# Moving the low part of turned queries ahead of the rows' normalisation, and a later switch to turned queries

## What was changed

In `half_0` of VectorE the low part of the turned queries of half h+1 comes directly after the second inverse sums, ahead of `norm_rows`, `conditions`, `transpose_inputs` and `residual`. The first turned half is 7 and not 6, so half 6 is made in plain form; the turned form begins in batch 2 (`switch`), at the end of its second half. Batch 1 follows batch 0's order: it normalises the rows of batch 3 in its second half, and makes the modulated rows of batch 2 after the first block transpose of its first half; batch 2 makes those of batch 3 in its first half and those of batch 4 in its second. SyncE, GpSimd and ScalarE lists of batches 1 and 2 are reordered to match, and the splitting of WQ by GpSimd is spread over batches 1 and 2.

```diff
-TURNED = (6, 2 * NB - 3)
+TURNED = (7, 2 * NB - 3)
 # SyncE
+            def batch_1():
                 load_rows(3)
+                move_probs(1, 0)
+                load_residual(0)
+                store_inputs(3)
+                load_rows(4)
+                move_probs(1, 1)
-            def batch(n, stored=True, rows=True, second=False, last=False, ahead=False):
-                if ahead:
+            def batch(n, stored=True, rows=True, switch=False, last=False, ahead=False):
+                if ahead and not switch:
                     store_queries(2 * n + 2, 0)
 # GpSimd
                 kv_lo(2, 0)
+                keep_probs(1, 0)
                 norms(3)
-                keep_probs(1, 0)
+                for k in range(KD):
+                    queries_split(0, k)
                 load_inputs(pool, 3)
-                for H in range(2):
-                    for k in range(KD):
-                        queries_split(H, k)
+            def batch_2():
+                keep_probs(1, 1)
+                norms(4)
+                kv_lo(3, 1)
+                rstd(3, 1, v_mv3, p_ve3, p_rs3, 1)
+                keep_probs(2, 0)
+                load_inputs(pool, 4)
+                for k in range(KD):
+                    queries_split(1, k)
 # ScalarE: kv_hi(b + 1) of batches 1 and 2 after the last normalise of half_0
-            batch(1, 1, second=True)
-            batch(2, 0, ahead=True)
+            batch(1, 1, early_on=True)
+            batch(2, 0, early_on=True)
 # VectorE, half_0
                 inverse_sums(h, 0)
-                if first or second:
+                if first or switch:
                     modulate(b + 1, 1 - par)
-                if norm and not first:
+                if steady:
                     norm_stats(b + 2)
                 if ahead:
                     q_turn(h + 2)
                 inverse_sums(h, 1)
-                if norm and not first:
+                if turned:
+                    q_lo_turned(h + 1, 1)
+                if steady:
                     norm_rows(b + 2)
                     conditions(b + 2)
                     transpose_inputs(b + 2)
                 if not first and not second:
                     residual(b - 2)
-                if turned:
-                    q_lo_turned(h + 1, 1)
-                for p in range(HP):
+                transpose_blocks(h, 0, 0)
+                if second:
+                    modulate(b + 1, 1 - par)
+                for p in (1, 2, 3):
                     transpose_blocks(h, 0, p)
 # VectorE, half_1
-                if first:
+                if first or second:
                     norm_stats(b + 2)
...
-                if first:
+                if first or second:
                     norm_rows(b + 2)
...
-                if first:
+                if first or second:
                     conditions(b + 2)
                     transpose_inputs(b + 2)
-                if norm and not first:
+                elif norm:
                     modulate(b + 2, par)
                 if ahead:
                     q_turn(h + 2)
                 if not final:
                     for p in (2, 3):
                         transpose_blocks(h, 1, p)
+                if switch:
+                    q_turn(h + 2)
 # TensorE, half_1
                 for tile in range(2):
                     v_unit(h, 1, par, tile, final=final)
+                if switch:
+                    q_turned(h + 2, b + 1, 1, 1 - par)
...
-            batch(2, 0, ahead=True)
+            batch(2, 0, switch=True)
```

More of the change, by code:

```diff
@@ L428, in batch @@
                 load_residual(n - 1)
-                if not second:
-                    store_sum(n - 2)
+                store_sum(n - 2)
                 if ahead:
@@ L466, in _ @@
             sp.wait_ge(p_const, 4)
-            batch(1, second=True)
+            batch_1()
             clear_rows(1)
-            with sp.Fori(2, NB - 3) as n:
+            batch(2, switch=True, ahead=True)
+            clear_rows(2)
+            with sp.Fori(3, NB - 3) as n:
                 batch(n, ahead=True)
@@ L633, in _ @@
             batch_1()
-            batch(2, 0, turned=False)
+            batch_2()
             with pool.Fori(0, LOOPS - 1) as i:
@@ L744, in tail_hi, with half_0 @@
                 tokens_hi(act, XT, PS[:, TOK_LAST[n], :], 2 * n, 2).then_inc(a_xth, 1)
-            def half_0(b, par, first=False, second=False, last=False, turned=False):
+            def half_0(b, par, early_on=False, first=False, last=False, turned=False):
                 h = 2 * b
@@ L750, in half_0 @@
                     q_hi(h + 1, 1)
-                if not first and not second and not last:
+                if not early_on and not last:
                     kv_hi(b + 1, 1 - par)
@@ L764, in half_0 @@
                     normalise(h, 0, p)
-                    if (first or second) and p == (1 if first else HP - 1):
+                    if early_on and p == (1 if first else HP - 1):
                         kv_hi(b + 1, 1 - par)
@@ L792, in half_1, with batch @@
                         v_all(h, 1, par, tile)
-            def batch(b, par, first=False, second=False, last=False, turned=False, ahead=False):
-                half_0(b, par, first, second, last, turned)
+            def batch(b, par, early_on=False, first=False, last=False, turned=False, ahead=False):
+                half_0(b, par, early_on, first, last, turned)
                 half_1(b, par, first, last, ahead)
@@ L822, in _ @@
                 values_hi(k)
-            batch(0, 0, first=True)
-            batch(1, 1, second=True)
-            batch(2, 0, ahead=True)
+            batch(0, 0, early_on=True, first=True)
+            batch(1, 1, early_on=True)
+            batch(2, 0, early_on=True)
             with act.Fori(0, LOOPS - 1) as i:
@@ L1001, in last_pt, with half_0 @@
                 last.then_inc(v_pt, 1)
-            def half_0(b, par, first=False, second=False, norm=True, turned=False, ahead=False):
+            def half_0(b, par, first=False, second=False, switch=False, norm=True, turned=False, ahead=False):
                 h = 2 * b
+                steady = norm and not first and not second
                 row_max(h, 0)
@@ L1024, in half_0, with half_1 @@
                     residual(b - 2)
-                if turned:
-                    q_lo_turned(h + 1, 1)
-                for p in range(HP):
+                transpose_blocks(h, 0, 0)
+                if second:
+                    modulate(b + 1, 1 - par)
+                for p in (1, 2, 3):
                     transpose_blocks(h, 0, p)
-            def half_1(b, par, first=False, second=False, final=False, norm=True, ahead=False):
+            def half_1(b, par, first=False, second=False, switch=False, final=False, norm=True, ahead=False):
                 h = 2 * b + 1
@@ L1072, in half_1, with batch @@
                         transpose_blocks(h, 1, p)
-            def batch(b, par, first=False, second=False, last=False, norm=True, turned=False, ahead=False):
-                half_0(b, par, first, second, norm, turned, ahead)
-                half_1(b, par, first, second, last, norm, ahead)
+                if switch:
+                    q_turn(h + 2)
+            def batch(b, par, first=False, second=False, switch=False, last=False, norm=True, turned=False, ahead=False):
+                half_0(b, par, first, second, switch, norm, turned, ahead)
+                half_1(b, par, first, second, switch, last, norm, ahead)
             norm_stats(0)
@@ L1169, in q_turned @@
                 if H == 0:
+                    pe.wait_ge(a_kvh, b + 1)
+                    pe.wait_ge(p_kvl, b)
+                    pe.wait_ge(v_qt, nth_turned(h) - 1)
+                else:
+                    pe.wait_ge(v_ol, h - 3)
+                if isinstance(h, int) and h == TURNED[0]:
                     pe.wait_ge(p_wql, 2 * KD)
@@ L1172, in q_turned @@
                     pe.wait_ge(p_kvl, b)
[L1173 to L1178, removed]
+                    pe.wait_ge(v_q, h)
                 kv = (KVH[par], KVL[par])
@@ L1286, in half_0, with half_1 @@
                     v_unit(h, 0, par, tile)
-            def half_1(b, par, first=False, final=False, turned=False, ahead=False):
+            def half_1(b, par, first=False, switch=False, final=False, turned=False, ahead=False):
                 h = 2 * b + 1
@@ L1304, in half_1, with batch @@
                     v_unit(h, 1, par, tile, final=final)
+                if switch:
+                    q_turned(h + 2, b + 1, 1, 1 - par)
                 if final:
                     output_projection(b - 1)
-            def batch(b, par, first=False, second=False, last=False, turned=False, ahead=False):
+            def batch(b, par, first=False, second=False, switch=False, last=False, turned=False, ahead=False):
                 half_0(b, par, first, second, turned, ahead)
-                half_1(b, par, first, last, turned, ahead)
```

(1 more changed line is left out.)

## What the kernel has to compute

```python
x_n = layer_norm(ctx, ln1_w, ln1_b)                  # 16 batches x 128 rows x 256
lat = layer_norm(layernorm(x), ln2_w, ln2_b) * (1 + cond[:, None]) + cond[:, None]
q = lat @ Wq.T                                       # 16 heads of 64
k, v = split(concat(x_n, lat, axis=rows) @ Wkv.T)    # 256 keys per batch
w = softmax(q k^T / 8);  x = x + (w v) @ Wo.T
x = x + experts(layernorm(x))                        # shared expert + 1 of 8 routed experts per row
```

## Baseline

| | |
|---|---|
| time, median of 3 | 731.17 us (730.46 to 731.64) |
| profiled execution | 730.38 us, its span 728.6 us |
| TensorE busy | 680.9 us (93%) |
| VectorE busy | 494.8 us (68%) |
| ScalarE busy | 431.3 us (59%) |
| GpSimd busy | 332.2 us (46%) |
| mean granted TensorE clock | 0.969 |

### Profiler output for the unedited kernel

One profiled execution on the slowest core, in us unless ns is written; L12 is line 12 of the kernel. 1 busy time (PEld: TensorE's weight loads), 2 busy tenths in 40 slices (PEclk: granted clock), 3 DMA queues, 4 the chain that ended last, 5 costly groups with the idle time before them and its releaser, 6 DMA issues. The chain is left out here.

```text
span 728.6 us, 17853 instructions
## 1 busy us (share of the span) xinstructions
PE 680.9 (93%) x5695; PEld 626.1 (86%) x5696; DVE 494.8 (68%) x1066; ACT 431.3 (59%) x1166; POOL 332.2 (46%) x532
## 2 busy tenths in 40 slices
PE   8887998898898898898898899999999999999997
PEld 8776987787887797787896898888889999999997
DVE  7747867877877878877878866637655677454443
ACT  4965777687787687687787786434226355222222
POOL 2836443454554554554558554106631155432333
PEclk9997999999999999999999999999999999999999
DMA  7633555556555556555555543300476999888880
GB/s 275 172 102 109 144 160 153 157 166 164 165 167 164 164 152 181 152 164 166 163 152 149 163 126 94 123 1 0 123 203 190 279 348 327 260 266 255 256 263 7
DMA packets 84464, 124.35 MB, mean 171 GB/s; under 512 B 30652, under 2 KB 47678, under 8 KB 84160
## 3 DMA queue, kind: packets, MB, share of 16 engines
q1 hardware_dynamic: 69472, 99.02, 45.0%
q0 software_dynamic: 11936, 24.68, 12.2%
q10 hardware_dynamic: 3008, 0.03, 0.3%
HBM read 70.03 MB, written 22.96 MB: 128 GB/s over the span
## 5 line engine op out<-in xcount | busy, mean ns | idle before, releaser
L1143 PE MATMUL PS<-BIG 128*128 128x256 f32 (+1 forms) x1308 | 228.4, 332 | 6.2 <-POOL BIG L509 4.4
L1143 PEld LDWEIGHTS PS<-BIG 128*128 128x128 f32 x1308 | 190.2, 192 | 31.0 <-issue 7.5
L724 ACT ACTIVATE PR<-PS,NMX 128x256 f32<-128x256 f32 x256 | 119.6, 487 | 73.9 <-DVE NMX L932 73.9
L2226 PE MATMUL PS<-XST,W 128*128 128x128 f32 x1012 | 116.7, 275 | 0.0
L2226 PEld LDWEIGHTS PS<-XST,W 128*128 128x128 f32 x1012 | 115.0, 192 | 0.1
L733 ACT ACTIVATE PR<-PR,RINV 128x256 f32<-128x256 f32 x256 | 106.1, 510 | 3.3 <-DVE RINV L939 3.3
L1220 PEld LDWEIGHTS PS<-BIG 64*128 64x128 f32 x768 | 54.2, 210 | 40.7 <-issue 34.5
L1220 PE MATMUL PS<-BIG 64*128 64x256 f32 x768 | 61.5, 313 | 28.6 <-DVE BIG L906 28.6
L944 DVE STREAM_TRANSPOSE PR<-PR 128x512 f32<-128x512 f32 x124 | 80.2, 685 | 2.0 <-ACT PR L733 0.6
L527 POOL DMA_DIRECT2D PT<-PR x128 | 64.2, 508 | 31.3 <-PE PS L1253 16.2
L932 DVE TENSOR_REDUCE NMX<-PS 128x4 f32<-128x1024 f32 x64 | 74.6, 1200 | 0.1
(11 more groups left out here) (193 smaller groups left out, 1130.7 us busy)
## 6 DMA issues: line engine op xcount, KB each, us to landing
PT<-PR SPq DMA_DIRECT2D x368, 64.0 KB, 2.5
W<-in_w SPq DMA_DIRECT2D x29, 640.0 KB
W<-in_w SPq DMA_DIRECT2D x21, 768.0 KB
PT<-PR POOLq DMA_DIRECT2D x128, 64.0 KB, 2.5
queries<-QT SPq DMA_DIRECT2D x24, 256.0 KB, 2.7
QF<-queries POOLq DMA_DIRECT2D x96, 64.0 KB, 2.3
turned<-CXN SPq DMA_DIRECT2D x15, 256.0 KB, 2.8
INT<-turned POOLq DMA_DIRECT2D x56, 64.0 KB, 2.7
```

Of the source, the lines that this page charges most:

```text
L724: last = act.activation(probs, logits, ACT.Exp, bias=NMX[:, g, own, p % 2:p % 2 + 1], accum_out=SUM[:, p, own:own + 1])
L1143: last = pe.matmul(dst, stat(s, k), mov(m, k), start=n == 0, stop=n == len(todo) - 1)
L2226: last = pe.matmul(h[:, P * c:P * (c + 1)], lhs13(W13[par], k, c), XST[par][:, :, k, :], start=k == 0, stop=k == KD - 1)
```

## On the chip

New time over old: 0.9564, so faster.

The changed kernel takes 698.62 us (median of 4, 697.79 to 699.35); the kernel before took 730.82 us beside it (median of 4, 728.41 to 731.64). The ratio is 0.9564, 95% interval 0.9539 to 0.9590: 32 us, 4.4% faster, where 27 us had been forecast (704 us, range 697 to 713).

What follows compares the result with a forecast made beforehand. TensorE has the most work but stalls once per batch; afterwards VectorE and ScalarE set the pace. 731.2 less 27.8 (loop) and 1 (start) gives 702.4, plus 1.6 for returning waits: 704 us, range 697 to 713.

Steps and rivals of the forecast that it cites:

- The wait that goes: TensorE before each batch's second logits, waiting for the turned queries' low part: 28.6 us in twelve waits, claimed to go.
- The loop's size: Batches 3 to 14, read along VectorE and ScalarE: 2.3 us a batch won, 27.8 us over twelve batches.
- waits that come back: Allowance of 1.6 us added to the summed 702.4 us, giving 704 us.
- these three waits: VectorE's for GpSimd's inverse deviation (0.53 us), ScalarE's for TensorE before the output's (0.83) and keys' (0.96) high parts.
- Who sets the pace afterwards: Steady loop after the change: VectorE and ScalarE, with TensorE waiting a little for the keys' or first queries' low part.
- The start: Batches 1 and 2: one VectorE stall removed, less extra work in batch 2; counted as 1 us gained.
- 4.6 us stall of VectorE on GpSimd: Batch 1, VectorE waiting for the inverse deviation: 4.6 us lost, part of it held not to be on the path.
- fuller batch 2: Batch 2 takes over a second modulation and a turn of the queries, costing about 1.8 us.
- The way it could have ended slower: VectorE's chain takes back the whole steady gain and batch 2 costs 3 us: 734 us; chance of slower 0.03.

## Looking back

### Why the prediction was right, and what it had mis-sized

**The main cause.** Once the low part of the turned queries is made ahead of the rows' normalisation, TensorE no longer stands still for some 2 us in each of batches 3 to 14, and its matmuls no longer run at the lower clock after that stop; this is most of the gain. The kernel got 32 us (4.4%) faster, 24.6 us of it in batches 3 to 14 and 7.4 us before batch 3, where the new order of batch 1 takes a stall off VectorE's path. With VectorE's low part of the turned queries moved up and nothing else changed, the kernel took 705.60 us against 728.44 (ratio 0.9673); with the new start and later switch and the low part left in its old place, 718.32 us (0.9861). The two ratios multiply to 0.954, the full change measured 0.9564: two separate gains that add within the noise, the first more than twice the second.

**The wait that goes.** The prediction took TensorE's wait for that low part, 28.6 us in twelve batches, to vanish, since the high part was there 3 us before VectorE came to the low part. Right: 3.4 us in three waits are left.

**The loop's size.** It read the gain along ScalarE and VectorE (0.53 + 0.83 + 0.96 us a batch), 27.8 us less 1.6 for waits that come back, so 26.2. Measured 24.6: right in size. The batch that it read was one with large waits; over all twelve batches of the trace these three waits add up to 25.2 us (5.9, 8.7 and 10.6), and none of them is left in batches 3 to 14 of the kernel after.

**What it said nothing of: TensorE's clock.** Some of the ScalarE waits that it added up were there because TensorE, once it had stood still for some 2 us, ran its next matmuls slower. In 8 of the 11 batches 3 to 13 the granted clock of the following stretch was about 0.88 and the stretch took 13.9 us; in the 3 others it was 1.00 and took 12.3 to 12.4. With 16 useless matmuls put into that wait, and VectorE's order unchanged, the kernel of before took 716.34 us against 729.62; batches 3 to 14 alone took 317.4 us in place of 330.5. So 13.1 us, over half of the loop's gain, came from the clock. The rest, some 11.5 us (317.4 us with these matmuls against 305.9 in the kernel after), came from the order. The sum was right although the forecast did not know of the clock, because the slow matmuls had left their mark in the waits that were summed: with the matmuls put in, the same three waits fell from 25.2 to 13.7 us. In that the size owes something to luck: the batch that was read was a slow one, with 2.3 us in the three waits read there, where a fast one has 0.9 to 1.0 us and would have given only 11 to 12 us for the loop.

**Who sets the pace afterwards.** It said VectorE and ScalarE, with TensorE waiting a little elsewhere. Right: 0.9 us more work on TensorE in each of twelve batches cost nothing (ratio 0.9571 against 0.9564), while two small reductions of 0.41 us each on VectorE in eleven batches made the loop 6.1 us longer; and TensorE now waits 8.8 us in eleven batches for the low part of the attention output.

**The start: the term that was mis-sized.** It counted 1 us won: a 4.6 us stall of VectorE on GpSimd, held to be only partly on the path, less 1.8 us for a fuller batch 2. Measured 7.4 us up to batch 3, and 10.4 us up to batch 2 (four other kernels with the same start gained 8.2 to 9.0 us up to batch 3). The stall was on the path as far as it was taken away: swapping two of GpSimd's operations in the kernel of before, so that the inverse deviation came ahead of a low part that waits for ScalarE, cut the stall by 3.5 us (4.59 to 1.04), brought the row maxima of batch 1's second half forward by the same 3.5 us beyond what the batch was already ahead, and the kernel to 724.86 us against 728.44. And the stall was not alone: a load of rows that came 1.9 us late and the normalisation itself stood ahead of the same row maxima; with them moved to the second half, these start at 49.07 us and not at 58.84. The fuller batch 2 does cost, 3.0 us between batch 2's and batch 3's first logits, where 1.8 us had been counted. In all, the loop was put 1.6 us too high and the start 6.4 us too low; the latter is why the kernel came out 5 us faster than forecast. The later switch alone is no loss (726.41 us against 728.44).

**The way it could have ended slower**, at 734 us with VectorE's chain taking back the whole gain, did not come about: VectorE's list did bind, but the work moved up filled a wait, and the three waits along it went.

### What to carry to other kernels

A short wait of TensorE that comes back in every round of a loop can cost a second time, because the matmuls behind it may run at the lower clock (here 1.5 us a round in most rounds, after waits of some 2 us); compare the granted clock and the length of equal stretches before sizing its removal, and a filler of constant matmuls shows how much of a gain is clock. In an engine's list, put what another engine waits for ahead of work that is only due later, and read a stall at the start with all that stands in line behind it, not by its own length. Read more than one round before multiplying by their number. When a reordering loses, look for the transfers that it delayed: the row maxima ahead of two transposes cost 5 us and made first the inputs and then the queries late, while only one transpose moved, with inputs and queries sent off earlier, took the kernel to 687.72 us.

### What was not expected of the hardware

Added work made the kernel faster: sixteen matmuls whose result is thrown away, in twelve waits of some 2 us, took 13.3 us off 729.6. And the same wait of 2.10 us on TensorE was followed by a granted clock of 1.00 in one batch (24 logits' matmuls in 1.70 us) and a fallen one in another (the same 24 in 2.73 us), with the same instructions in both batches; a wait of 3.44 us, in batch 13, left the clock at 1.00 too. Which of the two a batch gets is not explained by any run here.
